# Folding the projection into the plain attention state at the head of the convolution stage, and into the aggregated state between the last stage's first two steps

## The edit

The plain state (`state[:, 0]` of before) is masked, turned, folded and split at the head of `phase_b`, in PSUM banks that the convolution uses later; its two halves are kept in SBUF until `phase_c`. In `phase_c` only the aggregated state is folded. Slot 0 comes ahead of its transposes, slot 1 between its transposes and its fold, slots 2 to 4 behind the fold, and the wait for the low halves stands ahead of slot 5 (`LAST`). The denominators' selector `dsel` gets a semaphore of its own.

```diff
--- before.py
+++ after.py
@@ -715,6 +715,8 @@
         dw_t = [sb(f"dw_t{i}", [P, 4, P]) for i in range(2)]
         dw_hi, dw_lo = ([sb(f"dw_t_{half}{i}", [P, 4, P], F32R) for i in range(2)] for half in ("hi", "lo"))
         kv_sum = sb("kv_sum", [P, B, KVE])
+        state, state_t = sb("kv1_state", [P, B, C]), sb("kv1_state_t", [P, B, C])
+        fused_hi, fused_lo = keep["fused_hi"], keep["fused_lo"]
         kv2 = keep["kv2"]
         ps_dw = [bank(f"ps_dw{i}", [P, 2, TILES]) for i in range(2)]
         ps_tr = [bank(f"ps_tr{i}", [P, 4, P]) for i in range(2)]
@@ -738,6 +740,9 @@
         pw_made, pw_hi_made = sem("pw_made"), sem("pw_hi_made")
         pw_mm, pw_out = sem("pw_mm"), sem("pw_out")
         kv_mm, kv_out = sem("kvb_mm"), sem("kvb_out")
+        state_zeroed, state_ready = sem("kv1_state_zeroed"), sem("kv1_state_ready")
+        state_turned_mm, state_turned_out = sem("kv1_state_turned_mm"), sem("kv1_state_turned_out")
+        state_fused_mm, state_hi_done, state_lo_done = sem("kv1_state_fused_mm"), sem("kv1_fused_hi_done"), sem("kv1_fused_lo_done")
         pick_mm, pick_out = sem("pick_mm"), sem("pick_out")
         block = ctx.enter_context(nc.Block())
         HEAD_PAIRS, HEAD_CHUNKS = KINDS * PAIRS, 2 * CHUNKS
@@ -959,7 +964,20 @@
                     if within(h, HEADS) and s > 0:
                         turn(h, s - 1, k)
 
-            for s in range(KINDS):
+            pe.wait_ge(state_ready, 1)
+            for b in range(B):
+                mm = pe.transpose(ps_pw[b // 4][:, b % 4, :], state[:, b, :], ident)
+                if b % 4 == 3:
+                    mm.then_inc(state_turned_mm, 1)
+            for b in range(B):
+                if b % 4 == 0:
+                    pe.wait_ge(state_turned_out, b // 4 + 1)
+                mm = pe.matmul(ps_tr[b // 4][:, b % 4, :], state_t[:, b, :], keep["wproj_t"][:, 0:C], start=True, stop=True)
+                if b % 4 == 3:
+                    mm.then_inc(state_fused_mm, 1)
+            slot(0, 0)
+            pe.wait_ge(state_lo_done, 2)
+            for s in range(1, KINDS):
                 slot(0, s)
             with pe.Fori(1, HEADS) as h:
                 for s in range(KINDS):
@@ -1020,6 +1038,12 @@
                 act.wait_ge(keep["head_stored"][s], 16)
                 for span in SPANS:
                     load_edge(act, window[s], raw_dram, 0, s, TAIL, span, SIDES[0], preloaded[s])
+            for i in range(2):
+                act.wait_ge(state_turned_mm, i + 1)
+                act.copy(state_t[:, 4 * i:4 * i + 4, :], ps_pw[i][:]).then_inc(state_turned_out, 1)
+            for i in range(2):
+                act.wait_ge(state_fused_mm, i + 1)
+                act.copy(fused_hi[:, 0, 4 * i:4 * i + 4, :], ps_tr[i][:]).then_inc(state_hi_done, 1)
             for s in range(KINDS):
                 slot(0, s)
             with act.Fori(1, HEADS - 1) as h:
@@ -1091,9 +1115,20 @@
                         dve.wait_ge(pick_mm, h)
                         dve.tensor_copy(kv2[0:B * KVE, bass.ds((h - 1) * D, D)], ps_kv[1][0:B * KVE, 0:D]).then_inc(pick_out, 1)
 
+            sums = keep["kv1"][:].rearrange("p (b e) -> p b e", e=KVQ)
+            dve.memset(state[:], 0.0).then_inc(state_zeroed, 1)
+            dve.wait_ge(state_zeroed, 1)
+            for g in range(QUADS):
+                rows = slice(g * QUADRANT, (g + 1) * QUADRANT)
+                put = dve.tensor_copy(state[rows, :, rows], sums[rows, :, 0:QUADRANT])
+            put.then_inc(state_ready, 1)
             for j in range(UNROLL):
                 dve.wait_ge(keep["x1_stored"][j], 16 * SETS)
             dve.memset(window[2][:, 0:2, :], 0.0).then_inc(window_zeroed, 1)
+            for i in range(2):
+                dve.wait_ge(state_hi_done, i + 1)
+                dve.tensor_tensor(fused_lo[:, 0, 4 * i:4 * i + 4, :], ps_tr[i][:], fused_hi[:, 0, 4 * i:4 * i + 4, :].bitcast(F32),
+                                  ALU.subtract).then_inc(state_lo_done, 1)
             for s in range(KINDS):
                 slot(0, s)
             with dve.Fori(1, HEADS - 1) as h:
@@ -1127,10 +1162,9 @@
         q2 = [spare[:, UNROLL - AHEAD + j, :] for j in range(UNROLL)]
         q1 = sb("q1", [P, 4, STEP])
         ksum = sb("ksum", [P, 2, B])
-        state = sb("kv_state", [P, 2, B, C])
-        state_t = sb("kv_state_t", [P, 2, B, C])
+        state, state_t = sb("kv_state", [P, B, C]), sb("kv_state_t", [P, B, C])
         dsel = sb("ksum_by_head", [P, 2, B, 2 * HEADS])
-        fused_hi, fused_lo = sb("fused_hi", [P, 2, B, C], F32R), sb("fused_lo", [P, 2, B, C], F32R)
+        fused_hi, fused_lo = keep["fused_hi"], keep["fused_lo"]
         den, den_inv = sb("den", [P, P]), sb("den_inv", [P, 2, P])
         qs = sb("q_scaled", [P, 2, 2, STEP])
         qs_hi, qs_lo = sb("q_scaled_hi", [P, 4, 2, STEP], F32R), sb("q_scaled_lo", [P, 4, 2, STEP], F32R)
@@ -1144,9 +1178,10 @@
         x1_loaded = keep["x1_loaded"]
         q2_loaded = [sem(f"q2_loaded{j}") for j in range(UNROLL)]
         stored = [sem(f"stored{j}") for j in range(4)]
-        zeroed, spread_mm, kv_step, state_ready = sem("state_zeroed"), sem("spread_mm"), sem("kv_step"), sem("state_ready")
+        zeroed, spread_mm, kv_step, state_ready = sem("dsel_zeroed"), sem("spread_mm"), sem("kv_step"), sem("state_ready")
         turned_mm, turned_out, fused_mm = sem("state_turned_mm"), sem("state_turned_out"), sem("fused_mm")
         fused_hi_done, fused_lo_done = sem("fused_hi_done"), sem("fused_lo_done")
+        dsel_made = sem("dsel_made")
         q_mm, q_out = sem("q_mm"), sem("q_out")
         den_mm, den_done, inv_done = sem("den_mm"), sem("den_done"), sem("c_inv_done")
         bc_mm, qs_done, qs_hi_done, qs_lo_done = sem("bc_mm"), sem("q_scaled_done"), sem("q_scaled_hi_done"), sem("q_scaled_lo_done")
@@ -1158,8 +1193,7 @@
 
             return step.rearrange("p (t r e) -> p r t e", r=BR, e=4)
 
-        turn = [[ps_q[:].rearrange("p (b c) -> p b c", c=C), ps_d[:]],
-                [ps_p[i][:].rearrange("p (b c) -> p b c", c=C) for i in range(2)]]
+        turn = [ps_p[i][:].rearrange("p (b c) -> p b c", c=C) for i in range(2)]
 
         @block.sync
         def _(sp):
@@ -1248,22 +1282,24 @@
                 mm = pe.matmul(ps_b[:, b // 3, b % 3 * KV:(b % 3 + 1) * KV], kv2[0:B * KVE, :],
                                keep["pw_v"][0:B * KVE, b, :], start=True, stop=True)
             mm.then_inc(spread_mm, 1)
-            for s in range(2):
-                pe.wait_ge(state_ready, s + 1)
-                for b in range(B):
-                    mm = pe.transpose(turn[s][b // 4][:, b % 4, :], state[:, s, b, :], ident)
-                    if b % 4 == 3:
-                        mm.then_inc(turned_mm, 1)
-            for s in range(2):
-                for b in range(B):
-                    if b % 4 == 0:
-                        pe.wait_ge(turned_out, 2 * s + b // 4 + 1)
-                    mm = pe.matmul(turn[s][b // 4][:, b % 4, :], state_t[:, s, b, :], keep["wproj_t"][:, s * C:(s + 1) * C],
-                                   start=True, stop=True)
-                    if b % 4 == 3:
-                        mm.then_inc(fused_mm, 1)
-            pe.wait_ge(fused_lo_done, 2 * 2)
-            for j in range(UNROLL):
+            slot(0, 0)
+            pe.wait_ge(state_ready, 1)
+            for b in range(B):
+                mm = pe.transpose(turn[b // 4][:, b % 4, :], state[:, b, :], ident)
+                if b % 4 == 3:
+                    mm.then_inc(turned_mm, 1)
+            pe.wait_ge(dsel_made, 1)
+            slot(0, 1)
+            for b in range(B):
+                if b % 4 == 0:
+                    pe.wait_ge(turned_out, b // 4 + 1)
+                mm = pe.matmul(turn[b // 4][:, b % 4, :], state_t[:, b, :], keep["wproj_t"][:, C:2 * C], start=True, stop=True)
+                if b % 4 == 3:
+                    mm.then_inc(fused_mm, 1)
+            for j in range(2, LAST):
+                slot(0, j)
+            pe.wait_ge(fused_lo_done, 2)
+            for j in range(LAST, UNROLL):
                 slot(0, j)
             with pe.Fori(1, BANDS) as r:
                 for j in range(UNROLL):
@@ -1288,15 +1324,15 @@
                         act.wait_ge(qs_done, 2 * (n - 4) + 1)
                     act.activation(q1[:, j % 4, :], ps_q[:], ACT.Relu).then_inc(q_out, 1)
 
-            for s in range(2):
-                for i in range(2):
-                    act.wait_ge(turned_mm, 2 * s + i + 1)
-                    act.copy(state_t[:, s, 4 * i:4 * i + 4, :], turn[s][i]).then_inc(turned_out, 1)
-            for s in range(2):
-                for i in range(2):
-                    act.wait_ge(fused_mm, 2 * s + i + 1)
-                    act.copy(fused_hi[:, s, 4 * i:4 * i + 4, :], turn[s][i]).then_inc(fused_hi_done, 1)
-            for j in range(UNROLL):
+            slot(0, 0)
+            for i in range(2):
+                act.wait_ge(turned_mm, i + 1)
```

(32 more changed lines are left out.)

## What the kernel has to compute

```python
def _relu_linear_att(ms, H, W):
    B = ms.shape[0]
    d = DIM
    qkv = ms.reshape(B, -1, 3 * d, H * W).transpose(0, 1, 3, 2)
    q = jax.nn.relu(qkv[..., :d])
    k = jax.nn.relu(qkv[..., d:2 * d])
    v = qkv[..., 2 * d:]
    v = jnp.pad(v, ((0, 0), (0, 0), (0, 0), (0, 1)), constant_values=1.0)
    kv = jnp.einsum('bhnd,bhne->bhde', k, v)
    out = jnp.einsum('bhnd,bhde->bhne', q, kv)
    out = out[..., :-1] / (out[..., -1:] + ATT_EPS)
    return out.transpose(0, 1, 3, 2).reshape(B, -1, H, W)
...
qkv = jnp.einsum('oc,bchw->bohw', w_qkv, x)
dw = jax.lax.conv_general_dilated(qkv, w_dw, window_strides=(1, 1), padding=[(2, 2), (2, 2)], dimension_numbers=('NCHW', 'OIHW', 'NCHW'), feature_group_count=qkv.shape[1])
agg = jnp.einsum('goi,bgihw->bgohw', w_pw, dw.reshape(B, G, I, H, W)).reshape(B, G * O, H, W)
ms = jnp.concatenate([qkv, agg], axis=1)
att = _relu_linear_att(ms, H, W)
p = jnp.einsum('oc,bchw->bohw', w_proj, att)
return x + (batch norm of p)
```

## Where the time went without the edit

| | |
|---|---|
| time, median of 3 runs | 1293.81 us (1286.66 to 1293.83) |
| the profiled execution | 1286.13 us, span 1284.4 us |
| granted TensorE clock, mean | 0.924 |
| PE busy | 1080.2 us (84%) |
| DVE, ACT, POOL busy | 760.4, 538.0, 677.8 us |
| first stage | to about 415 us |
| second stage | about 416 to 1026 us |
| third stage | about 1026 to 1284 us |

### Profiler output for the unedited kernel

One profiled execution on the slowest core, in us unless ns is written; L12 is line 12 of the kernel. 1 busy time (PEld: TensorE's weight loads), 2 busy tenths in 40 slices (PEclk: granted clock), 3 DMA queues, 4 the chain that ended last, 5 costly groups with the idle time before them and its releaser, 6 DMA issues. The chain is left out here.

```text
span 1284.4 us, 43746 instructions
## 1 busy us (share of the span) xinstructions
PE 1080.2 (84%) x15975; PEld 781.4 (61%) x15975; DVE 760.4 (59%) x1497; ACT 538.0 (42%) x975; POOL 677.8 (53%) x872
## 2 busy tenths in 40 slices
PE   5999999998896487587777677778876889999998
PEld 4888888887785254354454444445543666666665
DVE  6888888887785334243343333334333468888887
ACT  4888888886784011121121121112111244444443
POOL 5878787877785533142332322333222136666666
PEclk9999999999998688797898888899887989999999
DMA  3577867868876999999999999999999547666773
GB/s 104 150 230 211 238 204 233 240 196 241 259 231 191 263 274 280 262 249 288 265 278 278 243 296 258 274 272 288 271 275 265 171 139 213 214 208 210 216 210 129
DMA packets 219237, 299.13 MB, mean 233 GB/s; under 512 B 24928, under 2 KB 165248, under 8 KB 206848
## 3 DMA queue, kind: packets, MB, share of 16 engines
q1 hardware_dynamic: 196672, 248.37, 66.5%
q10 hardware_dynamic: 9024, 37.06, 11.4%
q0 software_dynamic: 13504, 13.20, 4.7%
HBM read 197.77 MB, written 100.66 MB: 232 GB/s over the span
## 5 line engine op out<-in xcount | busy, mean ns | idle before, releaser
L878 PE MATMUL ps_dw<-window,bands 128*32 128x256 f32 x3072 | 225.9, 422 | 133.0 <-DMA window<-raw_qkv 120.1
L176 POOL DMA_DIRECT2D window<-raw_qkv x96 | 56.0, 583 | 361.1 <-PE ps_dw L878 345.0
L1317 POOL TENSOR_TENSOR q_scaled_lo<-q_scaled,q_scaled_hi 128x512 fp32r<-128x512 f32 x128 | 161.1, 1280 | 120.2 <-ACT q_scaled_hi L1284 120.2
L878 PEld LDWEIGHTS ps_dw<-window,bands 128*32 128x32 f32 x3072 | 91.9, 117 | 209.6 <-issue 171.2
L596 POOL TENSOR_TENSOR v<-raw_stage,consts 128x128 f32<-128x128 f32 x256 | 125.8, 528 | 73.8 <-issue 37.2
L515 DVE COPY raw_stage<-ps_qkv 128x384 f32 (+1 forms) x128 | 110.0, 859 | 51.9 <-PE ps_qkv L428 51.9
L1064 DVE COPY raw_stage<-ps_dw 128x512 f32<-128x512 f32 x128 | 88.0, 688 | 84.1 <-PE ps_dw L878 84.1
L180 POOL DMA_DIRECT2D window<-raw_qkv x188 | 115.2, 613 | 20.6 <-issue 4.9
L1284 ACT CAST q_scaled_hi<-q_scaled 128x512 fp32r<-128x512 f32 x128 | 76.4, 619 | 117.7 <-DVE q_scaled L1342 117.7
L986 ACT ACTIVATE raw_stage<-ps_pw 128x512 f32<-128x512 f32 x64 | 38.3, 599 | 198.2 <-PE ps_pw L915 193.6
L1066 DVE COPY raw_stage<-ps_dw 128x512 f32<-128x512 f32 x64 | 44.2, 690 | 124.0 <-PE ps_dw L878 124.0
(11 more groups left out here) (153 smaller groups left out, 2409.9 us busy)
## 6 DMA issues: line engine op xcount, KB each, us to landing
window<-raw_qkv SPq DMA_DIRECT2D x92, 512.0 KB, 19.7
raw_qkv<-raw_stage SPq DMA_DIRECT2D x45, 1024.0 KB, 5.5
window<-raw_qkv SPq DMA_DIRECT2D x92, 384.0 KB, 22.2
window<-raw_qkv ACTq DMA_DIRECT2D x92, 224.0 KB
x_in<-in_x SPq DMA_DIRECT2D x64, 256.0 KB, 3.2
x_steps<-x SPq DMA_DIRECT2D x64, 256.0 KB, 2.1
q_aggregated<-raw_stage SPq DMA_DIRECT2D x16, 1024.0 KB, 14.6
raw_stage<-q_aggregated SPq DMA_DIRECT2D x64, 256.0 KB, 3.4
```

What stands on the lines that cost most here:

```text
L878: mm = pe.matmul(ps_dw[k % 2][g * QUADRANT:(g + 1) * QUADRANT, c, :], bands[s][:, at:at + QUADRANT], pixels, start=True, stop=True)
L1317: pool.tensor_tensor(qs_lo[:, jb % 4, s, :], qs[:, jb % 2, s, :], qs_hi[:, jb % 4, s, :].bitcast(F32), ALU.subtract).then_inc(qs_lo_done, 1)
```

## Forecast, written ahead of the run

The last stage's head, a chain of small PE, DVE and ACT operations, was taken to hold back its steps; cutting it from 14 to 8 us gave 1293.8 less 6, about 1287.8 us, range 1280 to 1295.

## Timing with the edit

Run time went down by 0.87%.

| | before | after |
|---|---|---|
| time, median of 20 runs | 1293.6 us (1282.74 to 1304.33) | 1279.32 us (1273.03 to 1290.92) |
| ratio, 95% interval | | 0.9913 (0.9888 to 0.9938) |
| the profiled execution | 1286.13 us, span 1284.4 | 1276.36 us, span 1274.7 |
| third stage, from the first ps_b matmul to the end of the span | 258.0 us | 248.0 us |

A forecast was written before the change was run, and what follows sets the result against it.

The forecast's parts named there:

- the head of the last stage is a chain with nothing beside it: Last stage's head: small PE, DVE and ACT operations in turn, 14.13 us from spread matmuls to third step's ps_q matmul.
- The sum for what remains: Last stage's head, up to the third step: about 5.9 us of work plus 2 us, so 8 us in place of 14.
- the allowance of 2 us for a lower clock and gaps: Last stage's head: 2 us for the early ps_q matmul's lower clock and gaps left by masked state and copies.
- the rest of the stage costs what it did: Last stage from the sixth step on: each step costs the same as before, leaving the gain at 6 us.
- the early fold disappears in a DMA wait: Convolution stage's head: first convolution starts 3 us later, a delay that disappears in PE's 13.63 us idle time.
- The strongest way to the other side: Convolution stage: later edge loads put transfers 3 us behind, the gain is eaten, time 1298 us; slower had chance 0.04.

The follow-up runs named there:

- a second series: The changed kernel timed once more against the kernel before, on the same chip: 1282.78 us against 1288.22, ratio 0.9917 (0.9878 to 0.9956).

## Looking back

### Why the prediction was right in its mechanism and low in its size

The prediction gave 1287.8 us, a gain of 6. By the ratio the gain was 11.3 us (8.0 to 14.5) on 1293.6. The measured median of 1279.32 us lies 0.7 us under the low end of the range given, 1280. Of the 5.3 us that the gain is above the forecast, the profiles show 2.3 at the head of the last stage (8.3 in place of 6) and 1.4 in its steps; the rest stays open.

**The main cause.** The steps of the last stage start earlier, since half of the fold has left its head and the other half stands between parts of the first steps. The distance from the end of the state's spread matmuls to the third step fell from 14.13 to 5.79 us. Of that, 1.9 us is TensorE's clock, which in the profile before ran at its lower level there and in the profile after did not. With the higher clock on both sides it fell from 12.24 to 5.79, by 6.5 us, and with the lower clock on both sides from 14.13 to 6.48, by 7.7 (6.48 is from the changed kernel with PE's plain fold left out of the second stage). With the plain fold moved but no step mixed in, the distance was 11.30 us; as the clock fell during this fold, I estimate 9.7 at the higher clock, from what the same rows took in the changed kernel. So by estimate the smaller part, about 2.5 us, comes from the work taken out, and the larger, about 3.9, from the mixing.

**That the head of the last stage is a chain with nothing beside it** held. The chain of waits before went through all transposes and folds, then through the last ACT and DVE split, and PE stood idle for 1.40 us ahead of its first step. The changed kernel's chain has no split in it.

**The sum for what remains was near the measured one in its work, partly by luck, and too high by 2 us.** The prediction put 5.9 us of work and 2 us for the clock and gaps up to the third step. It measured 5.79 us in all, 5.2 of work and 0.6 of waiting: 1.45 from the spread's end to the transposes (a ps_q matmul and 0.59 us of waiting), 0.93 for eight transposes, 1.52 for the second step and 1.89 for eight folds. The folds were mis-sized by half: the row of the folds in the trace before says x16 with 1.95 us, and these 16 are the records of the aggregated state's eight fp32 matmuls, two each, not sixteen matmuls; the plain state's eight stand in rows of their own. The transposes went the other way: 1.91 us was their price at the lower clock, and at the higher one they took 0.93. The two errors, 0.9 us too little and 1.0 too much, cancel by luck. The step was put at 1.89, a distance that held waits for ACT, and took 1.52. The term that failed is the allowance of 2 us for a lower clock and gaps. The clock stayed high in both profiles of the changed kernel, and the copies hid behind the first two steps' matmuls; what was left of it is the 0.59 us wait. Where the clock did fall in this order of work, the distance was 6.48 us, still not 8.

**That the rest of the stage costs what it did** was wrong by 1.4 us. A step took 3.72 us before and 3.70 after. The kernel before with only the two tiles of the folded projection allocated elsewhere has the 3.70 too, so the new allocation does it, and over some 60 steps it makes 1.4 us. The tiles allocated behind these two move with them; which one's place matters was not shown. The prediction had no term for this. Together with the head this gives 6.5 + 1.4 = 7.9 us at equal clock, which is just the difference of the stage's lengths at the higher clock: 255.9 in the kernel before with one more matmul at the stage's head, which did not lengthen that head, and 248.0 in the changed kernel.

**That the early fold disappears in a DMA wait** held, with another size. The first convolution started 5.0 us later in its stage and not 3, as ACT's copy stood behind six load issues and the folds ran at the lower clock (3.78 us). PE's idle time ahead of the first mix fell from 13.63 to 7.96 us, and that mix came no later: 27.68 us behind the stage's first load before, 26.57 after. With the changed kernel's eight transposes and eight folds of the plain state left out there it was 27.65 us, and the time was 0.9896 (0.9837 to 0.9956) of the kernel before, not to be told from the changed kernel's 0.9913 (0.9888 to 0.9938). The strongest way to the other side, late edge loads that the DMA-bound stage carries to its end, did not come about: ACT had issued the last of its 15 loads there 25.08 us into the stage, 26.18 before, and from its first load to the end of its work the stage took 607.4 us, 610.2 before.

**What stays open.** The third stage accounts for 7.9 us at equal clock and for 10.0 in the two profiles first compared. Of the timed gain, 11.3 us (8.0 to 14.5) and in a second series 10.7 (5.7 to 15.7), the 10.0 lie well inside both intervals and the 7.9 at the edge of the first. Where the rest comes from was not shown; a few microseconds may come from the first two stages. That moving the tiles alone brings 4 us or more is ruled out (ratio 1.0017, 0.9975 to 1.0058, that is at most 3.2 us less). The start of the third stage lay anywhere from 1024.0 to 1033.2 us in the eight profiles. The second stage, from ACT's first load on, took 607.4, 610.8 and 614.6 us in the three with the plain fold on PE at its head, and 606.4 to 613.1 in the five without it, so no share of a few microseconds can be read from them. Whether the old order of work meets the lower clock more often is open as well.

### What to carry to other kernels

A fold, transpose or other setup that all steps wait for is a chain of short operations that go round the engines. Here taking work out of it gave an estimated 2.5 us, but putting the first steps, whose inputs are there already, into its waits gave 3.9 and took the last split off the chain. Each wait should stand ahead of the first part of the loop that reads the data, here the sixth of the slots into which the steps are cut, and not ahead of the loop. Before a row is halved or multiplied, one should know how many records one matmul leaves: here an fp32 fold left two and an fp32 transpose one.

### What the runs showed of the hardware

**The clock at one and the same place differs between profiles with the same order of PE work.** In three of eight profiles TensorE's granted clock fell in the first microseconds of the third stage. For the kernel before the change, stretches from the windows view (stretch, length, busy us and count of PE, PEld, DVE, ACT, POOL, then the granted clock, DMA share and GB/s):

```profile
1026.40:1028.90 2.50, 2.22 (x16) 1.92 (x16) 2.14 (x5) 0.00 (x0) 0.00 (x0) 0.84 0.39 118
1028.90:1031.40 2.50, 2.03 (x10) 2.04 (x11) 2.42 (x11) 0.62 (x2) 0.00 (x0) 0.50 1.01 289
```

and the same places in the kernel before with the two tiles moved:

```profile
1032.75:1035.25 2.50, 2.03 (x16) 1.84 (x16) 2.13 (x5) 0.00 (x0) 0.00 (x0) 1.00 0.38 111
1035.25:1037.75 2.50, 1.66 (x13) 1.43 (x14) 2.42 (x11) 1.07 (x2) 0.00 (x0) 1.00 0.93 267
```

0.50 is the level of 1.2 GHz and 1.00 that of 2.4. What PE does in the 5 us ahead of both is nearly the same (1.43 or 1.41 us and 1.59 or 1.60 us busy in the two stretches of 2.5 us before), and yet the eight transposes of the aggregated state took 1.91 us in one and 1.09 in the other. A pair of profiles can so hold 1.9 us that the change did not make. Where the tiles lie does not decide it: with them unmoved and one more matmul the clock was high, and with them moved and PE's plain fold left out it fell. But no kernel here was profiled twice with both levels at this place, so that one and the same kernel does both is not shown. The Trainium skill ("TensorE: Matmul & The Clock Gate", Part 1: The HAM clock gate) says of the slow matmuls at a kernel's start that their number is run-variable, the same kernel showing 6, 11 or 14 of them. These traces show a like scatter in the middle of a kernel: over the same eight transposes the clock was low in one profile (1.91 us), high in another (1.09) and fell in a third (1.46, with the plain fold moved and no step mixed in).

**How the tiles lie in SBUF can change the pace of fp32r matmuls a little.** With the two tiles moved a step of the last stage takes 3.70 us in place of 3.72, and the median record of the third kind of projection matmul fell from 400 to 394 ns. The lines are the source view of that matmul before,

```profile
L1225 PE MATMUL ps_p<-q_scaled_lo,fused_hi x128: 389/400/420, 1051.0 to 1280.8; 128*128 128x512 f32 x128
```

and with the tiles moved:

```profile
L1225 PE MATMUL ps_p<-q_scaled_lo,fused_hi x128: 392/394/417, 1046.5 to 1274.9; 128*128 128x512 f32 x128
```

The tiles allocated behind them move too, so which address matters was not separated.
